# Attention times values with the values stationary, in 32-column tiles, and a turn back by transposes

**Trace summary.** One profiled execution on the slowest core, in us unless ns is written; L12 is line 12 of the kernel. 1 busy time (PEld: TensorE's weight loads), 2 busy tenths in 40 slices (PEclk: granted clock), 3 DMA queues, 4 the chain that ended last, 5 costly groups with the idle time before them and its releaser, 6 DMA issues. The chain is left out here.

```text
span 712.7 us, 21703 instructions
## 1 busy us (share of the span) xinstructions
PE 573.4 (80%) x7334; PEld 408.2 (57%) x7334; DVE 570.3 (80%) x2027; ACT 505.1 (71%) x844; POOL 426.0 (60%) x682
## 2 busy tenths in 40 slices
PE   3467759999999998579999898899998656666665
PEld 2466624444444444368888787798887634444443
DVE  5889857788888886469999799879997668788884
ACT  4256566777777776578888588778885377777775
POOL 5223215454535455788888587868871267777774
PEclk9789969999999999869999899979998857776667
DMA  9812120000000000000000010000000001111101
GB/s 268 269 45 74 30 60 1 1 2 1 0 0 0 0 0 1 16 17 17 18 17 21 15 32 17 18 17 4 2 3 3 1 1 31 31 35 33 35 29 45
DMA packets 33165, 21.59 MB, mean 30 GB/s; under 512 B 1730, under 2 KB 30914, under 8 KB 33091
## 3 DMA queue, kind: packets, MB, share of 16 engines
q1 hardware_dynamic: 31216, 19.50, 9.4%
q10 hardware_dynamic: 1874, 1.06, 0.5%
HBM read 16.36 MB, written 4.19 MB: 29 GB/s over the span
## 5 line engine op out<-in xcount | busy, mean ns | idle before, releaser
L698 ACT ACTIVATE n<-X,nbias,rstd 128x128 f32 (+1 forms) x256 | 105.3, 485 | 57.4 <-POOL nbias L548 57.2
L932 PE MATMUL ps<-convT,vT 128*128 128x512 f16 x576 | 137.0, 383 | 1.3 <-ACT vT L727 1.3
L1038 PE MATMUL ps<-vx,pT 128*128 128x96 f32 x1024 | 136.1, 289 | 0.0
L1038 PEld LDWEIGHTS ps<-vx,pT 128*128 128x128 f32 x1024 | 125.5, 200 | 2.7
L428 DVE TENSOR_REDUCE habs<-h 128x1 f32<-128x512 f32 x128 | 85.8, 680 | 26.7 <-ACT h L738 20.3
L546 POOL TENSOR_TENSOR rstd<-veps,mhalf 128x4 f32<-128x4 f32 x64 | 64.7, 1012 | 70.2 <-DVE veps L359 60.2
L955 PE MATMUL ps<-wT,hqT 128*128 128x128 f16 x512 | 60.2, 251 | 53.2 <-ACT hqT L744 53.2
L579 POOL TENSOR_SCALAR hq<-h,hs 128x512 f16<-128x512 f32 x128 | 88.6, 692 | 10.1
L801 ACT COPY qqT<-ps 128x1024 f16<-128x1024 f16 (+1 forms) x66 | 65.0, 984 | 38.2 <-PE ps L980 36.7
L744 ACT ACTIVATE hqT<-ps 128x512 f16<-128x512 f16 x128 | 76.1, 594 | 19.6 <-PE ps L946 17.0
L955 PEld LDWEIGHTS ps<-wT,hqT 128*128 128x128 f16 x512 | 34.6, 109 | 94.9 <-ACT hqT L744 78.8
(11 more groups left out here) (105 smaller groups left out, 1153.0 us busy)
## 6 DMA issues: line engine op xcount, KB each, us to landing
ctxb<-in_ctx SPq DMA_DIRECT2D x32, 256.0 KB, 2.9
out<-X SPq DMA_DIRECT2D x16, 256.0 KB, 2.3
wall<-in_L_ffn_w ACTq DMA_DIRECT2D x4, 256.0 KB
qp<-in_operand_pads SPq DMA_DIRECT2D x8, 128.0 KB, 4.3
kp<-in_operand_pads SPq DMA_DIRECT2D x8, 128.0 KB, 3.3
X<-in_x SPq DMA_DIRECT2D x1, 512.0 KB, 4.9
tables<-in_rope_tables SPq DMA_DIRECT2D x1, 321.0 KB, 5.3
pad<-in_operand_pads SPq DMA_DIRECT2D x1, 288.0 KB, 16.7
```

The lines of the kernel that those rows point to most:

```text
L698: o = S.activation(n[:, p, t, :], xt_(i, t), ACT.Identity, bias=nbias[:, t:t + 1], scale=rstd[:, t:t + 1])
L932: T_.matmul(hid, vT[:, p, tap, vh, 2 * t:2 * t + 2, :].rearrange("p b q -> p (b q)"), convT[:, wh, tap, :], start=first_mm, stop=False)
L1038: o = T_.matmul(ps[:, 6 + k, q * VW:q * VW + AVN], pT[:, k, at:at + P], vx[:, p, t, q * VW:q * VW + AVN], start=True, stop=True)
```

**Old kernel.**

| | before |
|---|---|
| time, median of 3 runs | 711.88 us (711.21 to 713.86) |
| the profiled execution, time / span | 714.51 / 712.7 us |
| busy over the span: PE, PEld, DVE, ACT, POOL | 573.4, 408.2, 570.3, 505.1, 426.0 us |
| stretch 400 to 433 us (in C): PE, DVE, ACT busy, PE clock | 31.35, 29.31, 26.05 of 33 us, 0.96 |
| stretch 467 to 500 us (in C): PE, DVE, ACT busy, PE clock | 32.81, 30.00, 27.01 of 33 us, 0.95 |
| stretch 565 to 575 us (start of D): PE, DVE, ACT busy, PE clock | 2.05, 5.47, 5.21 of 10 us, 0.56 |

**Reference program.**

```python
x = x + _L1_xattn_ref(_layernorm(x, axis=-1), ctx_1024, ctx_1024, 16)
...
scores = jnp.einsum('bqhd,bkhd->bhqk', q, k) * scale + bias[None]
attn = jax.nn.softmax(scores, axis=-1)
out = jnp.einsum('bhqk,bkhd->bqhd', attn, v)
return out.reshape(B, T, H)
```

**Modification.** The values of a head pair (16 values and two columns of ones, padded to 32) become the stationary operand, and 64 columns of the exponentials move; four head pairs go to four column tiles. The result of a tile is transposed (values on partitions). VectorE copies it from PSUM to SBUF (`evac_o`), TensorE turns it back by two fp32 transposes (`tr_o`), and the normalisation reads that as one instruction over 128 partitions in place of four over 64. `s2` puts the two heads of a pair, and no longer the two sequences, on the two halves of the partitions. The values are laid out by four copies of half the width in place of two.

```diff
+                def evac_o(T, t):
+                    v.wait_ge(c_av, T + 1)
+                    wait(v, c_otr, T - 1)
+                    V.tensor_copy(OT[:, t % 2, :, :].rearrange("p s q -> p (s q)"), ps[:, 6, 0:2 * P]).then_inc(c_OT, 1)
...
                 def inverse_sums(T, t):
-                    v.wait_ge(c_av, T + 1)
-                    V.reciprocal(rden[:, t % 2, :, :], values_out(t)[:, :, :, 2 * HD]).then_inc(c_rden, 1)
+                    v.wait_ge(c_otr, T + 1)
+                    V.reciprocal(rden[:, t % 2, :, :], values_out()[:, :, 2 * HD:2 * HD + 2]).then_inc(c_rden, 1)
...
-                    for b in range(2):
-                        for hp in range(2):
-                            src = slice(SEQ * hp, SEQ * (hp + 1))
-                            o = V.tensor_tensor(
-                                O[SEQ * b:SEQ * (b + 1), p, t, :].rearrange("p (h w d) -> p h w d", w=2, d=HD)[:, :, hp, :],
-                                values_out(t)[src, :, b, HD * hp:HD * (hp + 1)],
-                                rden[src, t % 2, :, b:b + 1].broadcast_to([SEQ, HEADS // 2, HD]), ALU.mult)
-                    o.then_inc(c_o, 1)
+                    V.tensor_tensor(O[:, p, t, :].rearrange("p (q x d) -> p q x d", x=2, d=HD),
+                                    values_out()[:, :, 0:2 * HD].rearrange("p q (x d) -> p q x d", x=2),
+                                    rden[:, t % 2, :, :].unsqueeze(3).broadcast_to([P, PAIRS, 2, HD]), ALU.mult).then_inc(c_o, 1)
...
                         if there(gn):
                             evac_k(T + 1, t1)
+                        if there(i - 1):
+                            evac_o(T - 4, t)
                         if there(i):
                             maxima(T, p, t)
...
                     for b in range(2):
-                        rows = slice(SEQ * b, SEQ * (b + 1))
-                        w = 2 * HD + 1
-                        o = S.copy(vx[rows, p, :, 0:HEADS // 2 * VW].rearrange("p t (h w) -> p t h w", w=VW)[:, :, :, b * w:b * w + 2 * HD],
-                                   ctxb[rows, c, :, :].rearrange("p t (h w) -> p t h w", w=2 * HD))
+                        for x in range(2):
+                            vb = vx[SEQ * x:SEQ * (x + 1), p, :, b * PAIRS * VW:(b + 1) * PAIRS * VW].rearrange("p t (u w) -> p t u w", w=VW)
+                            cb_ = ctxb[SEQ * b:SEQ * (b + 1), c, :, :].rearrange("p t (u w) -> p t u w", w=2 * HD)
+                            o = S.copy(vb[:, :, :, HD * x:HD * (x + 1)], cb_[:, :, :, HD * x:HD * (x + 1)])
...
-                                    o = T_.matmul(ps[c, 2 + f_, at:at + SEQ], kbd[rows, t, r, b, x, :], qqT[rows, k, 1, r, c],
+                                    o = T_.matmul(ps[keys, 2 + f_, at:at + SEQ], kbd[rows, t, r, b, x, :], qqT[rows, k, 1, r, c],
                                                   start=True, stop=True)
...
                     t_.wait_ge(c_exp, T + 1)
-                    wait(t_, c_o, T - 1)
-                    for q in range(HEADS // 2):
-                        at = ((q % 2) * 4 + q // 2) * P
-                        o = T_.matmul(ps[:, 6 + k, q * VW:q * VW + AVN], pT[:, k, at:at + P], vx[:, p, t, q * VW:q * VW + AVN],
-                                      start=True, stop=True)
+                    wait(t_, c_OT, T)
+                    for half in range(2):
+                        for b in range(2):
+                            for u in range(4):
+                                q = 4 * half + u
+                                at = ((q % 2) * 4 + q // 2) * P + b * SEQ
+                                w = (b * PAIRS + q) * VW
+                                o = T_.matmul(ps[VROWS * u:VROWS * (u + 1), 6, half * P + b * SEQ:half * P + (b + 1) * SEQ],
+                                              vx[:, p, t, w:w + VROWS], pT[:, k, at:at + SEQ], start=True, stop=True)
                     o.then_inc(c_av, 1)
+
+                def tr_o(T, k):
+                    t_.wait_ge(c_OT, T + 1)
+                    wait(t_, c_o, T)
+                    for half in range(2):
+                        o = T_.transpose(ps[:, 7, half * P:(half + 1) * P], OT[:, k, half, :], ident)
+                    o.then_inc(c_otr, 1)
...
                         if there(i):
                             s1(T, t % 2, t)
+                        if there(i - 1):
+                            tr_o(T - 4, t % 2)
                         if there(gn) or there(gm):
                             wait(t_, c_qqT, T + 1)
```

More of the change, by code:

```diff
@@ L30 @@
 SLOT = 32
-VW = 2 * (2 * HD + 1)
-AVN = 96
+PAIRS = HEADS // 2
+VW = 2 * HD + 2
+VROWS = 32
 EPS = 1e-5
@@ L166, in program @@
         kp = sb("kp", [P, 2, G, HEADS, SLOT], F16)
-        vx = sb("vx", [P, 2, G, HEADS // 2 * VW + AVN - VW])
+        vx = sb("vx", [P, 2, G, 2 * PAIRS * VW + VROWS - VW])
         qqT = sb("qqT", [P, 2, 2, 4, P], F16)
@@ L171, in program @@
         pT = sb("pT", [P, 2, 2 * HID])
-        rden = sb("rden", [P, 2, HEADS // 2, 2])
+        OT = sb("OT", [P, 2, 2, P])
+        rden = sb("rden", [P, 2, PAIRS, 2])
         O = sb("O", [P, 2, G, D])
@@ L216, in program @@
         c_rden, c_o, c_vx = sem("c_rden"), sem("c_o"), sem("c_vx")
+        c_OT, c_otr = sem("c_OT"), sem("c_otr")
         block = es.enter_context(nc.Block())
@@ L490, in maxima, with values_out @@
                                     AX.X, ALU.max, negate=True).then_inc(c_max, 1)
+                def evac_o(T, t):
+                    v.wait_ge(c_av, T + 1)
+                    wait(v, c_otr, T - 1)
+                    V.tensor_copy(OT[:, t % 2, :, :].rearrange("p s q -> p (s q)"), ps[:, 6, 0:2 * P]).then_inc(c_OT, 1)
+                def values_out():
+                    return ps[:, 7, 0:2 * P].rearrange("p (q w) -> p q w", w=VROWS)
                 def inverse_sums(T, t):
-                    v.wait_ge(c_av, T + 1)
-                    V.reciprocal(rden[:, t % 2, :, :], values_out(t)[:, :, :, 2 * HD]).then_inc(c_rden, 1)
+                    v.wait_ge(c_otr, T + 1)
+                    V.reciprocal(rden[:, t % 2, :, :], values_out()[:, :, 2 * HD:2 * HD + 2]).then_inc(c_rden, 1)
                 def normalise(T, p, t, i):
@@ L499, in normalise @@
                     v.wait_ge(c_rden, T + 1)
-                    for b in range(2):
-                        for hp in range(2):
-                            src = slice(SEQ * hp, SEQ * (hp + 1))
-                            o = V.tensor_tensor(
-                                O[SEQ * b:SEQ * (b + 1), p, t, :].rearrange("p (h w d) -> p h w d", w=2, d=HD)[:, :, hp, :],
-                                values_out(t)[src, :, b, HD * hp:HD * (hp + 1)],
-                                rden[src, t % 2, :, b:b + 1].broadcast_to([SEQ, HEADS // 2, HD]), ALU.mult)
-                    o.then_inc(c_o, 1)
-                def values_out(t):
-                    return ps[:, 6 + t % 2, 0:HEADS // 2 * VW].rearrange("p (h b w) -> p h b w", h=HEADS // 2, b=2)
+                    V.tensor_tensor(O[:, p, t, :].rearrange("p (q x d) -> p q x d", x=2, d=HD),
+                                    values_out()[:, :, 0:2 * HD].rearrange("p q (x d) -> p q x d", x=2),
+                                    rden[:, t % 2, :, :].unsqueeze(3).broadcast_to([P, PAIRS, 2, HD]), ALU.mult).then_inc(c_o, 1)
                 def body(i, c):
@@ L674, in value_constants @@
                 g.wait_ge(zeros, 3)
-                for b in range(2):
-                    POOL.memset(vx[SEQ * b:SEQ * (b + 1), :, :, 0:HEADS // 2 * VW].rearrange(
-                        "p a t (h w) -> p (a t) h w", w=VW)[:, :, :, b * (2 * HD + 1) + 2 * HD], 1.0).then_inc(zeros, 1)
+                for x in range(2):
+                    POOL.memset(vx[SEQ * x:SEQ * (x + 1), :, :, 0:2 * PAIRS * VW].rearrange(
+                        "p a t (u w) -> p (a t) u w", w=VW)[:, :, :, 2 * HD + x], 1.0).then_inc(zeros, 1)
                 g.wait_ge(zeros, 5)
@@ L1020, in s2 @@
                     for r in range(4):
[L1021 to L1024, removed]
+                        for b in range(2):
+                            at = (r * 2 + b) * SEQ
+                            c = slice(SEQ * b, SEQ * (b + 1))
+                            for x in range(2):
+                                keys = slice(SEQ * x, SEQ * (x + 1))
                                 for f_ in range(2):
                                     rows = slice(2 * SLOT * f_, 2 * SLOT * (f_ + 1))
-                                    o = T_.matmul(ps[c, 2 + f_, at:at + SEQ], kbd[rows, t, r, b, x, :], qqT[rows, k, 1, r, c],
+                                    o = T_.matmul(ps[keys, 2 + f_, at:at + SEQ], kbd[rows, t, r, b, x, :], qqT[rows, k, 1, r, c],
                                                   start=True, stop=True)
@@ L1034, in av @@
                     t_.wait_ge(c_exp, T + 1)
-                    wait(t_, c_o, T - 1)
-                    for q in range(HEADS // 2):
-                        at = ((q % 2) * 4 + q // 2) * P
```

(11 more changed lines are left out.)

**Outcome.** Run time went up by 1.1%.

The changed kernel takes 720.05 us (median of 4 runs, 718.93 to 720.98) against 712.19 us before: the ratio is 1.0107, 95% interval 1.0081 to 1.0133. It is slower by 7.9 us.

A forecast was written before the change was run, and what follows sets the result against it. The prediction took a loop between TensorE and VectorE within one stage C tile, 4.1 us as before, to bound the kernel; moments and clock add 0.2 us a tile, 13 us over 64 tiles, giving 725 us, range 702 to 750.

The forecast's parts named there:

- The product at 0.6 to 1.2 us, likeliest 0.9: Stage C, TensorE: product with the values, 32 records at 20 to 40 ns each, down from 1.86 us.
- VectorE's gain of 0.2 us a tile: Stage C, VectorE: normalisation falls from 0.9 us a tile to about 0.3, an added copy costs about 0.4.
- transposes back of 0.3 us: Stage C, TensorE: two added fp32 transposes of the output cost 0.3 us, from 4.2 us for 28.
- The loop at 4.1 us, against 4.1 us a tile before: Stage C: key transposes through masking, output copy, transposes back, second scores and product to next key transposes; 4.1 us, no less than before.
- 0.2 us more a tile, 13 us in all: Stage C: moments tile and lower clock taken together, 0.2 us more in each of 64 tiles, 13 us.
- Half a microsecond more in the tile with the layer norm's moments: Stage C: the tile where VectorE also forms the moments takes about 0.5 us more, once in four.
- A lower clock because TensorE waits: Stage C: TensorE waits some 0.9 us a tile, so its part of the loop lengthens a little; stage D had 0.6 to 0.7.
- The way to the other side, 702 us by a product of 0.55 us: Stage C: four column tiles overlap fully, clock holds, tile passes in 3.9 us; faster by over 0.5% given chance 0.25.

**Why the prediction was right, and which of its terms were off.**

The forecast was slower, 725 us (702 to 750); measured were 720.05 us, a ratio of 1.0107.

**Main cause.** The change takes 57 us of work off TensorE and 22 off VectorE, and turns the tile's round in the attention into a closed chain: key transposes, key masking on VectorE, output copy on VectorE, transposes back, query transposes, ScalarE's copy of the transposed queries, next key transposes. That chain lasts about 3.9 us, while the kernel before ran most rounds (44 of 63) in 3.55 us, and its shortest in 3.45. TensorE's wait for the output copy, 1.0 us in every tile, holds what the cheaper product saved. With the output copy moved ahead of the key masking, and nothing else, the kernel took 695.95 us (ratio 0.976 to the kernel before); with the transposes back moved behind the second scores instead, 697.9 us (0.978). An unused second copy on the chain cost 29 us, the same copy off it nothing.

**The product at 0.6 to 1.2 us, likeliest 0.9: right in range, too long at its likeliest, and not on the chain.** It is busy 0.65 us. Where nothing else holds up the next key transposes, they start 0.59 us after it (seen in the kernel with the transposes back moved), where it was 1.86 before, a factor of 3.2. The Trainium skill ("TensorEngine Tiling (Array Packing)", section Theoretical Speedup) allows a stationary side of 32 columns up to four times the speed; the trace, with 3.2, stays below that. In the changed kernel 0.91 us pass, because TensorE waits 0.26 us more for ScalarE's copy of the queries. The same page of the Trainium skill warns, in its section PSUM Bottleneck, that after such a speedup the copy out of PSUM may become the bottleneck; the trace agrees in that TensorE waits 1.0 us a tile for the output copy. The two reordered kernels show that with its 0.41 us unchanged, its place in the order made a difference of some 25 us.

**VectorE's gain of 0.2 us a tile, and transposes back of 0.3 us: right in size.** The normalisation is one instruction of 0.29 us against four in 0.9, the copy 0.41; the transposes back take 0.27 us from start to start. By the profile's page VectorE's busy time falls by more, 22 us or 0.35 us a tile; there a stretch in which two instructions overlap counts once.

**The loop at 4.1 us, against 4.1 us a tile before: right that a loop closes and sets the round, wrong on its last links.** One round after sums to 3.95 us; typical rounds last 3.71 to 3.98. The forecast closed the loop through query transposes, second scores and product, 1.8 us together. The trace closes it through query transposes and ScalarE's copy of them, 1.83 us, a path that the forecast had not priced; second scores and product, with the query transposes 1.57 us to the product's end, run in its shadow. That the two sums agree is luck: a product taken too long stood in for a copy left out. No run changes ScalarE's copy; this link is read from the trace and from the wait in the code.

**0.2 us more a tile, 13 us in all: the size was partly luck.** The pace before was counted from instructions in a stretch of 100 us; by the starts of the second scores, over 55 rounds with the turns of the program's loop among them, it is 3.94 us before and 4.11 after (3.72 with either reordering). So 0.17 us stand beside the forecast 0.2. But the forecast took the loop as no longer than the pace before, and made up its 0.2 us from the layer norm's moments and the clock, which both failed, as told next. The measured 0.17 us come from the loop itself, which takes 3.90 us in rounds that took 3.55 before. The stage as a whole lost 6.1 us: 9.3 in those 55 rounds and 1.1 in the three before them, less 4.3 in the last five, in which the stage drains and which the forecast had left out.

**Half a microsecond more in the tile with the layer norm's moments: wrong.** These rounds take about 3.95 us, like the rest. VectorE finishes the moments just as the key transposes finish: in such a round the masking starts 0.07 us behind the start of the last moments instruction, with no idle time:

```profile
445.60 0.16 DVE L362 TENSOR_SCALAR veps<-mv 128x4 f32<-128x4 f32 x1
...
445.67 0.86 DVE L483 TENSOR_SCALAR kbd<-ps,tables 128x512 f16<-128x512 f16 x2
```

The time that VectorE loses to the chain in other rounds is what absorbs the moments here. Before, these were the slow rounds (4.84 us), since TensorE then waited 1.2 us for the late maxima. The step that failed is thus a term taken as an addition that was slack already paid for.

**A lower clock because TensorE waits: wrong for this change.** Between 340 and 500 us the granted clock was 0.93 after and 0.95 before. It came true only with 0.33 us more of waiting in three tiles of four: 0.75 in the kernel with the second copy on the chain.

**The way to the other side, 702 us by a product of 0.55 us: wrong on what shortens the chain.** The product came close to that, 0.59 us, and the kernel was still slower, since the product is not on the chain at the full clock. Moving one step in the order of one engine was worth more: 696 to 698 us.

Not settled by a run of its own is the split of the 6.1 us in stage C into rounds that lost (15.6 us in 44 rounds) and gained (6.2 us in 7, and 4.3 us in the last five); it is read from the two traces.

**What to carry to other kernels.**

When a change adds a hand-over between two engines, write down the orders of all engines that hand work on and follow the chain, along every wait in the code, until it closes on itself: its length is a floor of the round, however idle the engines are. Here the last link ran through ScalarE, which the forecast had left out. A new step belongs in each engine's order where its input has long been ready and its output is not yet needed. A copy of unused data placed once on the suspected chain and once off it shows, in two runs, whether latency or work sets the time.

**What the runs showed of the hardware that was not expected.**

TensorE's clock held at 0.93 in stage C although TensorE was idle for 1.0 us in one piece, and 0.2 to 0.4 in another, in each round of 3.9, and fell to 0.75 when a further 0.33 us of waiting was put into three rounds of four (waits of up to 1.4 us). At the lower of the two levels (1.2 GHz in place of 2.4) the key transposes took 0.61 us instead of 0.38, and rounds 4.7 to 5.5 us instead of 4.2; with it the delay was 29 us, where the longer rounds at the full clock account for 16.

Both kernels also lose time where the program's loop turns back: TensorE's key transposes there waited 2.78 and 2.85 us before and 3.95 and 3.65 us after for no releaser that the profile shows, and the next round or two ran at the lower clock. The round at the turn took 7.2 to 7.3 us before and 8.0 to 8.5 us after, but before lost more in the round that follows (5.6 and 6.2 us against 5.1), so the two turns differ by only 0.3 us.
